# A second expert layer whose tokens go to their two experts alone, by indirect transfers

### What is the reference?

```python
def _L1_ffn_ref(x, router_w, w1, w2, w3):    # 8 experts, TOP_K = 2, hidden width 341
    flat = x.reshape(-1, C)
    probs = jax.nn.softmax(flat @ router_w.T, axis=-1)
    topk_probs, topk_idx = jax.lax.top_k(probs, TOP_K)
    topk_probs = topk_probs / (jnp.sum(topk_probs, axis=-1, keepdims=True) + 1e-09)
    onehot = jax.nn.one_hot(topk_idx, N_EXPERTS, dtype=flat.dtype)
    gates = jnp.einsum('nk,nke->ne', topk_probs, onehot)
    h1 = jnp.einsum('nc,ehc->neh', flat, w1)
    h3 = jnp.einsum('nc,ehc->neh', flat, w3)
    h = jax.nn.silu(h1) * h3
    y = jnp.einsum('neh,ech->nec', h, w2)
    return jnp.einsum('ne,nec->nc', gates, y).reshape(B, T, C)
...
x = x + _L1_ffn_ref(_layernorm(x, axis=-1)[None], ...)[0]
```

### Which lines change?

A table of rows in DRAM, `slots`, has a region of 4096 rows for each of the 8 experts, and 7 spare tiles of 512 rows. It is filled with zeros in the first expert layer. `dispatch` takes the place of the router of the last part: it finds the two experts of each token and, by matmuls with constant triangles, the token's row in each expert's region; it turns x to rows of tokens and writes each token to its two rows, in 64 indirect transfers of 128 rows. `routed_experts` goes through 23 tiles of 512 rows (as many as 8192 rows in 8 regions can need); each tile's expert and first row are read from SBUF into registers, and the expert's record of weights is copied within SBUF into a ring of three. A tile is turned to features, goes through one expert, is turned back and is stored over its rows. `combine` gathers the two rows of each token by 64 indirect transfers, multiplies by the gates and adds x. The output is stored as tokens by features.

```diff
+EXPERTS = 8
+SLOT_TILES = (2 * N + EXPERTS * (W - 1)) // W
+SPARE = EXPERTS * N
+IDLE_TILES = SLOT_TILES - 2 * N // W
+SLOT_ROWS = SPARE + IDLE_TILES * W
+ROW_CONSTS = 64 + 64 + 2 * SLOT_TILES * EXPERTS
...
+                if clear is not None:
+                    rows, cleared = clear
+                    sp.wait_ge(blank_ready, 1)
+                    for n in range(SPARE // (16 * P)):
+                        sp.dma_start(rows[n * 16 * P:(n + 1) * 16 * P, :].rearrange("(p k) d -> p (k d)", p=P),
+                                     blank[:, :]).then_inc(cleared, 16)
+                    for n in range(IDLE_TILES):
+                        sp.dma_start(rows[SPARE + n * W:SPARE + (n + 1) * W, :].rearrange("(p k) d -> p (k d)", p=P),
+                                     blank[:, 0:W]).then_inc(cleared, 16)
...
+class ExpertRecords:
+    def __init__(self, s, count, ups, widths):
+        self.ups, self.hidden, self.blocks = ups, sum(widths), len(widths)
+        self.up_size, self.down_size = ups * self.hidden, len(widths) * P
+        self.size = 2 * (self.up_size + self.down_size)
+        self.all = s.sbuf("records", [P, count, self.size], F32R)
+    def up_at(self, part):
+        return part * self.up_size
+    def down_at(self, part):
+        return 2 * self.up_size + part * self.down_size
...
+def dispatch(nc, stage, xn, w_router, identity_dram, cols_dram, row_dram, slots_dram, cleared, guard, weights, plan):
...
+            @block.tensor
+            def _(pe):
+                pe.wait_ge(loaded, 64)
+                for t in range(TILES):
+                    last = nc.tensor.matmul(logit_ps[:, t, :], xn[:, t * P:(t + 1) * P], wr[:, :],
+                                            start=True, stop=True)
+                last.then_inc(logits, 1)
+                for c in range(CHUNKS):
+                    if c >= 4:
+                        pe.wait_ge(tok_ready, c - 3)
+                    for t in range(4):
+                        last = nc.tensor.transpose(turn_ps[:, c % 4, t * P:(t + 1) * P],
+                                                   xn[:, (4 * c + t) * P:(4 * c + t + 1) * P], ident[:, :])
+                    last.then_inc(turned, 1)
+                pe.wait_ge(ones_ready, 1)
+                pe.wait_ge(both_ready, 1)
+                for h in range(2):
+                    last = nc.tensor.matmul(sums_ps[:, h:h + 1], both[:, 16 * h:16 * h + 16, :].rearrange(
+                        "p t e -> p (t e)"), ones[:, :], start=True, stop=True)
+                last.then_inc(sums_mm, 1)
+                flat = place_ps[:, :, :].rearrange("p t e -> p (t e)")
+                nc.tensor.matmul(flat, before, both[:, :, :].rearrange("p t e -> p (t e)"), start=True, stop=False)
+                pe.wait_ge(sums_ready, 1)
+                for h in range(2):
+                    nc.tensor.matmul(flat, tile_sums[:, h, :], prefix[h], start=False, stop=h == 1)
+                for h in range(2):
+                    last = nc.tensor.matmul(counts_ps[:, :], tile_sums[:, h, :], total_of, start=h == 0, stop=h == 1)
+                last.then_inc(place_mm, 1)
+            @block.scalar
+            def _(act):
+                act.wait_ge(shifted, 1)
+                nc.scalar.activation(prob[:, :, :], prob[:, :, :], ACT.Exp).then_inc(powers, 1)
+                for c in range(CHUNKS):
+                    act.wait_ge(turned, c + 1)
+                    nc.scalar.copy(x_tok[:, 4 * c:4 * c + 4, :], turn_ps[:, c % 4, :].rearrange(
+                        "p (t d) -> p t d", t=4)).then_inc(tok_ready, 1)
+                act.wait_ge(weights.loaded, 16 * len(weights.loads))
+                for whole, high, _low in weights.splits:
+                    nc.scalar.copy(high, whole).then_inc(high_ready, 1)
+            @block.gpsimd
+            def _(pool):
+                nc.gpsimd.iota(rank_i[:, :, :], [[0, TILES], [-1, E]], base=E, channel_multiplier=0).then_inc(ranked, 1)
+                pool.wait_ge(cleared, (SPARE // (16 * P) + IDLE_TILES) * 16)
+                pool.wait_ge(pos_ready, 1)
+                for t in range(TILES):
+                    if t % 4 == 0:
+                        pool.wait_ge(tok_ready, t // 4 + 1)
+                    for k in range(2):
+                        nc.gpsimd.indirect_dma_start(
+                            slots_dram, bass.IndirectOffsetOnAxis(plan.pos[:, k, t:t + 1], 0), x_tok[:, t, :], None,
+                        ).then_inc(scattered, 16)
+                pool.wait_ge(scattered, 2 * TILES * 16)
+            @block.vector
+            def _(dve):
+                steps = 0
+                def done(ins):
+                    nonlocal steps
+                    steps += 1
+                    ins.then_inc(step, 1)
+                    dve.wait_ge(step, steps)
+                def wide(a):
+                    return a.rearrange("p (t o) -> p t o", o=1).broadcast_to([P, TILES, E])
...
+                nc.vector.tensor_tensor(both[:, :, :], pick1[:, :, :], pick2[:, :, :], ALU.add).then_inc(both_ready, 1)
+                dve.wait_ge(sums_mm, 1)
+                nc.vector.tensor_copy(tile_sums[:, :, :], sums_ps[:, :].rearrange(
+                    "p (h o) -> p h o", o=1).broadcast_to([P, 2, P])).then_inc(sums_ready, 1)
+                dve.wait_ge(place_mm, 1)
+                done(nc.vector.tensor_tensor(
+                    left[:, :, :], place_ps[:, :, :],
+                    region.rearrange("p (o e) -> p o e", o=1).broadcast_to([P, TILES, E]), ALU.add))
+                done(nc.vector.tensor_copy(counts[:, :], counts_ps[0:1, :]))
+                done(nc.vector.tensor_tensor(pick1[:, :, :], pick1[:, :, :], left[:, :, :], ALU.mult))
+                done(nc.vector.tensor_tensor(pick2[:, :, :], pick2[:, :, :], left[:, :, :], ALU.mult))
+                done(nc.vector.tensor_reduce(pos_f[:, 0, :], pick1[:, :, :], AX.X, ALU.add))
+                done(nc.vector.tensor_reduce(pos_f[:, 1, :], pick2[:, :, :], AX.X, ALU.add))
+                nc.vector.tensor_copy(plan.pos[:, :, :], pos_f[:, :, :]).then_inc(pos_ready, 1)
+                done(nc.vector.tensor_tensor(total[:, :], best[:, 0, :], best[:, 1, :], ALU.add))
...
+                dve.wait_ge(high_ready, len(weights.splits))
+                for whole, high, low in weights.splits:
+                    nc.vector.tensor_tensor(low, whole, high, ALU.subtract)
+        s.clear_sems()
...
+def routed_experts(nc, stage, weights, plan, widths, identity_dram, slots_dram):
...
+    IN, RING = 4, 3
...
+                def rows_of(tile):
+                    first = sp.value_load(plan.row[0:1, tile:tile + 1], min_val=0, max_val=SLOT_ROWS - W)
+                    return bass.ds(first, W)
+                def load(tile):
+                    if tile >= IN:
+                        sp.wait_ge(turned, tile - IN + 1)
+                    sp.dma_start(slots[:, tile % IN, :, :], slots_dram[rows_of(tile), :].rearrange(
+                        "(p k) d -> p k d", k=4)).then_inc(slots_in[tile % IN], 16)
+                def load_weights(tile):
+                    e = sp.value_load(plan.expert[0:1, tile:tile + 1], min_val=0, max_val=EXPERTS - 1)
+                    if tile >= RING:
+                        sp.wait_ge(y_mm, tile - RING + 1)
+                    sp.dma_start(wt[:, tile % RING, :].bitcast(F32),
+                                 records[:, bass.ds(e * weights.size, weights.size)].bitcast(F32)
+                                 ).then_inc(wt_in[tile % RING], 16)
+                def store(tile):
+                    rows = rows_of(tile)
+                    sp.wait_ge(tok_ready, tile + 1)
+                    sp.dma_start(slots_dram[rows, :].rearrange("(p k) d -> p k d", k=4),
+                                 y_tok[:, tile % 2, :, :]).then_inc(stored[tile % 2], 16)
+                records = weights.all[:, :, :].rearrange("p e w -> p (e w)")
+                sp.dma_start(ident[:, :], identity_dram).then_inc(ident_in, 16)
+                load(0)
+                for tile in range(RING):
+                    load_weights(tile)
+                    load(tile + 1)
+                for tile in range(SLOT_TILES):
+                    if tile + RING < SLOT_TILES:
+                        load_weights(tile + RING)
+                    store(tile)
+                    if tile + IN < SLOT_TILES:
+                        load(tile + IN)
+                sp.wait_ge(stored[0], (SLOT_TILES + 1) // 2 * 16)
+                sp.wait_ge(stored[1], SLOT_TILES // 2 * 16)
+            @block.tensor
+            def _(pe):
+                def turn(tile):
+                    pe.wait_ge(slots_in[tile % IN], (tile // IN + 1) * 16)
+                    if tile:
+                        pe.wait_ge(x_low, tile)
+                    for k in range(4):
+                        last = nc.tensor.transpose(turn_ps[:, k * P:(k + 1) * P], slots[:, tile % IN, k, :], ident[:, :])
+                    last.then_inc(turned, 1)
```

(280 more changed lines are left out.)

95 lines of the change are left out of this document (93 added, 2 removed).

### Where does the old version spend its time?

One profiled execution on the slowest core, in us unless ns is written; L12 is line 12 of the kernel. 1 busy time (PEld: TensorE's weight loads), 2 busy tenths in 40 slices (PEclk: granted clock), 3 DMA queues, 4 the chain that ended last, 5 costly groups with the idle time before them and its releaser, 6 DMA issues. The chain is left out here.

```text
span 2725.2 us, 32384 instructions
## 1 busy us (share of the span) xinstructions
PE 2414.6 (89%) x9099; PEld 1436.3 (53%) x9194; DVE 2147.4 (79%) x3056; ACT 1767.4 (65%) x2781; POOL 77.5 (3%) x43
## 2 busy tenths in 40 slices
PE   7999966999998438999998999999999964999999
PEld 2444425888885214445444444444454423777777
DVE  3788835777775369899998989999999944788888
ACT  2444423888885378788777888887887721555555
POOL 0000002000000000000000000000000002000000
PEclk8999977999999659999999999999999985999999
DMA  2666513123210123222212121212222130321210
GB/s 95 229 243 243 210 72 64 32 43 49 31 31 36 60 66 93 73 63 70 70 46 77 46 77 46 85 43 73 62 66 72 47 126 3 79 46 31 54 38 31
DMA packets 55843, 205.87 MB, mean 76 GB/s; under 512 B 6049, under 2 KB 6945, under 8 KB 46017
## 3 DMA queue, kind: packets, MB, share of 16 engines
q1 hardware_dynamic: 55762, 205.00, 25.9%
HBM read 196.31 MB, written 8.67 MB: 75 GB/s over the span
## 5 line engine op out<-in xcount | busy, mean ns | idle before, releaser
L1219 ACT ACTIVATE rows_raw<-rows_u,rows_big_gap 128x512 bf16<-128x512 f32 x1344 | 859.8, 711 | 105.4 <-DVE rows_picked L1337 104.6
L1141 PE MATMUL rows_sel_ps<-rows_picked,attn_vz 128*102 128x512 bf16 x2048 | 554.7, 392 | 75.5 <-DVE rows_sums L1273 59.7
L1333 DVE SCALAR_TENSOR_TENSOR rows_picked<-rows_u,attn_gap,rows_edges 128x512 bf16<-128x512 f32 x704 | 505.7, 740 | 51.6 <-PE rows_sel_ps L1141 30.2
L1337 DVE TENSOR_TENSOR rows_picked<-rows_raw,rows_edges 128x1536 bf16<-128x1536 bf16 (+1 forms) x512 | 434.7, 849 | 25.8 <-ACT rows_raw L1219 24.5
L718 DVE TENSOR_TENSOR ffn_hid_low<-ffn_hid,ffn_hid_high 128x512 fp32r<-128x512 f32 (+1 forms) x480 | 332.9, 707 | 113.0 <-ACT ffn_hid_high L674 107.2
L1141 PEld LDWEIGHTS rows_sel_ps<-rows_picked,attn_vz 128*102 128x102 bf16 x2048 | 260.8, 129 | 296.6 <-DVE rows_sums L1273 80.9
L1131 PE MATMUL rows_pair_ps<-rows_edges,attn_vz 128*102 128x512 bf16 x1024 | 308.7, 389 | 1.6 <-DVE rows_edges L1265 1.6
L674 ACT CAST ffn_hid_high<-ffn_hid 128x512 fp32r<-128x512 f32 (+1 forms) x480 | 289.0, 620 | 16.4 <-DVE ffn_hid L750 16.4
L685 ACT ACTIVATE ffn_hid<-ffn_up_ps,experts_bup 128x512 f32<-128x512 f32 x288 | 199.0, 695 | 69.0 <-PE ffn_up_ps L659 68.4
L269 PE MATMUL graph_feat_ps<-graph_sim,graph_g 128*128 128x512 f32 x512 | 232.9, 598 | 5.0 <-ACT graph_sim L299 5.0
L299 ACT ACTIVATE graph_sim<-graph_sim 128x2048 f32<-128x2048 f32 x64 | 122.3, 1911 | 158.9 <-DVE graph_sim L335 158.9
(11 more groups left out here) (175 smaller groups left out, 3281.4 us busy)
## 6 DMA issues: line engine op xcount, KB each, us to landing
rows_adj<-adj SPq DMA_DIRECT2D x138, 512.0 KB, 3.6
graph_adj<-adj SPq DMA_DIRECT2D x64, 1024.0 KB, 4.7
ffn_gates<-gates SPq DMA_DIRECT2D x16, 2048.0 KB, 15.4
staged_up<-up SPq DMA_DIRECT2D x1, 2728.0 KB, 13.2
staged_up<-up SPq DMA_DIRECT2D x1, 2304.0 KB, 9.1
staged_down<-down SPq DMA_DIRECT2D x1, 2304.0 KB, 12.8
rows_xn<-xn SPq DMA_DIRECT2D x9, 256.0 KB, 4.1
front_x<-x_t SPq DMA_DIRECT2D x2, 1024.0 KB, 7.3
```

The costliest lines, as they stand in the source:

```text
L1141: last = nc.tensor.matmul(sel_ps[0:2 * PART, i, :], vz[:, j, 2 * g + i // 2, at:at + 2 * PART], picked[:, j % RING, i, :], start=first, st ...
L1219: last = nc.scalar.activation(raw[:, j % RAW, i, :], u[:, h, :], ACT.Relu, bias=big_gap[:, j, h:h + 1], scale=-BIG)
L1333: nc.vector.scalar_tensor_tensor(out=picked[:, j % RING, i, :], in0=u[:, h, :], scalar=gap[:, j, h:h + 1], in1=edges[:, j, :], op0=ALU.is_ ...
L1337: nc.vector.tensor_tensor(picked[:, j % RING, mine:GROUP, :], raw[:, j % RAW, 0:by_act(g, j), :], edges[:, j:j + 1, :].broadcast_to([P, by ...
```

### What were the times without the change?

| | |
|---|---|
| median time | 2730.44 us |
| span of the profiled execution, from its first to its last instruction | 2725.2 us |
| TensorE matmuls busy (PE) | 2414.6 us, 89% |
| VectorE busy (DVE) | 2147.4 us, 79% |
| ScalarE busy (ACT) | 1767.4 us, 65% |
| GpSimd busy (POOL) | 77.5 us, 3% |
| moved by DMA | 205.87 MB, mean 76 GB/s |

### Did it help?

The edit hardly moved the run time (+0.39%).

The changed kernel takes 2738.64 us, the median of four runs (2734.58 to 2743.01), against 2729.89 us before on the same chip: a ratio of the runs of 1.0039, with a 95% interval of 1.0023 to 1.0054 (the two medians alone give 1.0032). It is slower by 0.4%. The profiled execution has a span of 2732.8 us, 7.6 us more than before.

What follows compares the result with a forecast made beforehand. Elementwise work (8.3 us a tile) was to bound the experts, with GpSimd's transfers on the path: 2304 + 83 + 8 + 199 + 83 + 6 = 2683 us of span, 5 us more when timed, so 2688 us, range 2630 to 2785 us.

Steps and rivals of the forecast that it cites:

- The second expert layer is bound by TensorE: Second expert layer: TensorE sets the pace, 398 us for 64 pairs; 23 tiles would take 143 us at that pace.
- A tile takes 8.3 us: Expert tiles: three blocks of about 2.0 us elementwise work, x split and y copy make 8.3 us, above TensorE's 6.2 us.
- 199 us for all with filling and draining: All expert tiles with 8 us of filling and draining: 199 us, 208 us less than from 2317.9 us to the end.
- the copies of the weights, one tile ahead: Expert tiles: each copies its expert's 1.1 MB of weights within SBUF one tile ahead, which should just fit.
- An indirect transfer costs 1.3 us: Scatters and gathers on GpSimd, one after another: 1.3 us each as an estimate, 166 us for 128.
- Scatters 83 us: Between the router and the experts: 64 indirect scatters issued by GpSimd with nothing else to do, 83 us.
- start of the experts 8 us: Between the scatters and the expert tiles: 8 us for the experts to start.
- gathers and end 89 us: After the experts: 83 us for 64 indirect gathers, then 6 us for the last gather, sum and store.
- The positions are ready at about 2304 us: End of the routing: tokens' positions ready at about 2304 us, where the router's chain had ended at 2303.5 us.
- Clearing the regions costs nothing: First expert layer: clearing 18.6 MB of regions runs under its end and should cost nothing.
- It ends slower if an indirect transfer takes 2 us: Scatters and gathers: 2 us of GpSimd each would make about 2778 us; break-even near 1.63 us; chance of slower 0.28.

### Why was the prediction wrong: the pace of the tiles?

The main cause of the measured outcome is an order in SyncE's queue. Each tile's load stood behind the store of the tile four before it, and TensorE waited 2.7 us in each of 19 tiles, 51 us in all. With each load issued one store sooner in that queue, and nothing else changed, the kernel took 2675.86 us, 1.8% faster than before, where the change as it was made is 0.4% slower. With the copies of the weights left out the wait stayed at 52.8 us, so contention with them is not its cause. The other large cost, foreseen, is the indirect transfers: 128 of them one after another on GpSimd at 1.26 us. With half of them left out the kernel took 2657.66 us, 76 us less than with all.

Point by point:

- *The second expert layer is bound by TensorE, and 23 tiles in place of 64 pairs take away most of its matmuls.* Right. The products in the tiles keep their 0.39 us each, and TensorE's busy time falls by 212 us over the span.
- *A tile takes 8.3 us: three blocks of silu, product and rounded copy, one after another, with the split of x and the copy of y; 199 us for all with filling and draining.* This step failed, and it is the one that turned the sign. The tiles took 9.71 us each, 246 us from the first load to the first gather, 47 us more than the 199 us forecast. The elementwise chain did not set the pace at all: with the loads ahead, a tile took 7.18 us, and TensorE was busy for 94% of it. So the step was wrong twice: it took the wrong engine as the limit, and it did not follow the queue that feeds the tiles. Only the second turned the sign: with the loads ahead the same stretch took 191.0 us, 8 us less than the forecast, and the kernel gained 47 us on the one before (2675.86 against 2722.91 us), where 42 us had been forecast. That 199 us lies near 191 is luck, since the limit it was worked out from was the wrong one. The step looked at the copies of the weights, one tile ahead, and found that they just fit; the load of the tile's own rows, in the same queue and behind the store, it never timed.
- *An indirect transfer costs 1.3 us, taken between bounds of 0.3 and 4.1 us; 166 us for 128.* Right, by a guess that came out, for the bounds gave it little support: 0.96 and 0.94 us with 0.30 us between two, 1.26 us. The Trainium skill, page "DMA: Bandwidth & Descriptors", section "Latency and other measured facts", puts the first byte of a transfer by the software path at about 1 us, for the emission of descriptors. The profile has these transfers in a software queue (software_dynamic, 8.40 MB) and shows something of the same size, 0.96 us of GpSimd for a scatter, though that is the time for which GpSimd is busy and not the time to the first byte.
- *Scatters 83 us, start of the experts 8 us, gathers and end 89 us.* Close: 88.2 us to the end of the last scatter, 9.7 us from there to the first load, 86.4 us from the first gather to the end. The scatters' 5 us more come from two long ones, 7.4 us over the price of two others, told below.
- *The positions are ready at about 2304 us.* Right: the first scatter started at 2302.2 us.
- *Clearing the regions costs nothing.* Nothing can be seen of it: the attention's first reduction on GpSimd starts at 929.2 us, and before the change at 930.8 us.
- *It ends slower if an indirect transfer takes 2 us.* The time did end slower, but by another way. The transfers had the price that was forecast.

Put in one sum: 2688 us were forecast with 199 us of tiles. With 246 us in its place, the 5 us of the scatters, and the other terms as measured (3 us less together), the same sum gives 2738 us, and 2738.64 us were measured.

### What carries over to other kernels?

SyncE issued its transfers here in the order of its program, so a load ahead is only as early as the last wait before it in that queue: put the loads whose place is free ahead of stores that wait for the end of the pipeline, and count the ring of buffers from there. Indirect transfers were priced by the instruction (1.26 us for 128 rows, and 1 ns a row between 64 and 128), one after another on GpSimd, so routing pays only if what it saves outweighs their number, or if other work runs beside them. After a change of stage, work out the pace from every queue that feeds it, the issuing queue too, and not from the engines' durations alone.

### What did the runs show of the hardware?

- Waits can cost more than their length. The same tile stretch had TensorE busy for 149.17 us at a granted clock of 1.00, that is at 2.4 GHz throughout, when it waited little, and for 160.46 us at a mean of 0.94 with 51 us of waits spread over it: part of that stretch ran at the lower level of 1.2 GHz. The surcharge differs from trace to trace: with the same 19 waits, 50 to 53 us in all, TensorE was busy for 152.84 us at 0.98 (without the copies of weights), for 169.49 at 0.90 (with half of the rows) and for 171.97 at 0.89 (with half of the transfers). So the 11 us between the first two are no fixed price.
- GpSimd's transfers may be held up by VectorE. Two of the 64 scatters were long, while VectorE subtracted the rounded weights from the full ones. The timeline:

```profile
2305.05 0.96 POOL L920 DMA_INDIRECT slots<-route_x_tok,back_plan_pos  x1 [0.30 <-issue]
...
2306.02 5.84 DVE L1006 TENSOR_TENSOR back_records<-staged_up,back_records 128x5456 fp32r<-128x5456 f32 x1
2306.32 6.38 POOL L920 DMA_INDIRECT slots<-route_x_tok,back_plan_pos  x1 [0.31 <-issue]
2311.78 3.35 DVE L1006 TENSOR_TENSOR back_records<-staged_down,back_records 128x3072 fp32r<-128x3072 f32 x1
2313.00 2.96 POOL L920 DMA_INDIRECT slots<-route_x_tok,back_plan_pos  x1 [0.30 <-issue]
2316.27 0.95 POOL L920 DMA_INDIRECT slots<-route_x_tok,back_plan_pos  x1 [0.30 <-issue]
```

  Each of the two ends 0.8 us behind a subtraction, and together they cost 7.4 us more than two others. That the one holds the other is argued from this alignment and from all five traces of the changed kernel and the experiments having a scatter of 6.37 us or more here; it was not tried by itself. The Trainium skill, page "SBUF — State Buffer", section "Who interferes with whom", states that a VectorE instruction with two SBUF inputs contends with a GpSimd instruction that reads SBUF, that the order of issue decides which of them is blocked, and that a probe saw an instruction of the subtraction's kind (`tensor_tensor`) not stall DMA. The trace fits the first two: each subtraction has two inputs in SBUF and started before the long scatter, which took 6.38 us in place of 0.96. If the subtraction is the cause, these indirect transfers differ from that probe.
